# The work between the last attention unit and the expert stage, put in another order

### What does this kernel compute?

```python
h = _layernorm(x) * (1 + ca) + sa
x = x + ga * attention(h)                       # 16 heads, window 128
h = _layernorm(x) * (1 + cb) + sb
xn = w_norm * h * rsqrt(mean(h * h) + 1e-6)     # 256 features
logits = xn @ w_router                          # 32 experts, top 4, capacity 128
sh = (silu(xn @ sw_gate) * (xn @ sw_up)) @ sw_down      # sw_*: 256x704, 704x256
out = x + gb * (experts(xn) + sigmoid(xn @ w_shared_gate) * sh)
```

### Which lines change?

- ScalarE loads the silu table and does the first silu, and VectorE its product, in the last step of the pipeline and no longer behind it. The silus 3 to 5 of pair 0 come after the last normalisation's square roots, so that the flush up to there has three function table loads where it had five.
- The last gate and up product of pair 0 is written to another bank (`U[2]`) and waits for `hidden` 1 instead of `hidden` 3. `hidden` 3 goes behind the normalised rows on VectorE.
- TensorE does the first three chunks of down tile 0 of pair 0 ahead of the transposes of the normalised rows, and the other three behind them, each with a wait of its own.
- The last chunk of every down tile, of all four pairs, has 96 rows in place of 64; GpSimd writes zeros to rows 64 to 95 of both operands once.

```diff
--- before.py
+++ after.py
@@ -20,6 +20,7 @@
 FR = FS - FB
+FW = 96
 NPAIR = B // 2
@@ -232,7 +233,9 @@
         def gu_banks(q, f):
-            return GU_FLUSH if (q, f) == (0, 1) else GU[f % 2]
+            if q == 0 and f in (1, FT - 1):
+                return GU_FLUSH if f == 1 else (XB, U[2])
+            return GU[f % 2]
@@ -278,8 +281,8 @@
         fin_done = [sem(f"fin_done{q}") for q in range(NPAIR)]
-        sw_hi_done, sw_lo_done, sh_ps, sg2_done, hs_done, dn_ps, shrow_done = (
-            sem(n) for n in ("sw_hi_done", "sw_lo_done", "sh_ps", "sg2_done", "hs_done", "dn_ps", "shrow_done"))
+        sw_hi_done, sw_lo_done, sh_ps, sg2_done, hs_done, dn_ps, shrow_done, pads = (
+            sem(n) for n in ("sw_hi_done", "sw_lo_done", "sh_ps", "sg2_done", "hs_done", "dn_ps", "shrow_done", "pads"))
@@ -659,6 +662,16 @@
+            def silu_of(q, f):
+                act.wait_ge(sh_ps, FT * q + (f + 1))
+                if f >= 2 or later(q):
+                    act.wait_ge(hs_done, FT * q + (f - 1))
+                gate, up = gu_banks(q, f)
+                if f < FT - 1:
+                    act.activation(sg2[:, f % 2, :], gate[:, :], ACT.Silu).then_inc(sg2_done, 1)
+                else:
+                    act.activation(sg2[0:FR, f % 2, :], up[FR:2 * FR, :], ACT.Silu).then_inc(sg2_done, 1)
...
             prepare_norm(0)
@@ -698,16 +711,9 @@
                 hooks(n)
...
-            def silu_of(q, f):
-                act.wait_ge(sh_ps, FT * q + (f + 1))
-                if f >= 2 or later(q):
-                    act.wait_ge(hs_done, FT * q + (f - 1))
-                gate, up = gu_banks(q, f)
-                if f < FT - 1:
-                    act.activation(sg2[:, f % 2, :], gate[:, :], ACT.Silu).then_inc(sg2_done, 1)
-                else:
-                    act.activation(sg2[0:FR, f % 2, :], up[FR:2 * FR, :], ACT.Silu).then_inc(sg2_done, 1)
+                if n == NU:
+                    act.preload_act_table_set("silu_and_others")
+                    silu_of(0, 0)
@@ -732,18 +738,16 @@
-            silu_of(0, 0)
             silu_of(0, 1)
...
             post_std(LAST, 0, 2)
-            silu_of(0, 3)
             post_squares(LAST, 0)
             post_squares(LAST, 1)
-            act.preload_act_table_set("natural_log_exp_and_others")
             post_rms(LAST)
-            silu_of(0, 4)
-            silu_of(0, 5)
+            act.preload_act_table_set("silu_and_others")
+            for f in range(3, FT):
+                silu_of(0, f)
             post_xnt(LAST, 0)
@@ -866,6 +870,11 @@
                 scatter(LAST - 1, c)
...
+            pool.wait_ge(y_ps, 2 * NPAIR)
+            pool.memset(hs[FR:FW, FT - 1, :], 0.0).then_inc(pads, 1)
+            pool.memset(swd[FR:FW, FT - 1, :], 0.0).then_inc(pads, 1)
+            pool.wait_ge(pads, 2)
@@ -1208,6 +1217,14 @@
+            def hidden(q, f):
...
+                fw = min(PN, FS - f * PN)
+                dve.wait_ge(sg2_done, FT * q + (f + 1))
+                if f == 0 and later(q):
+                    dve.wait_ge(dn_ps, TT * q)
+                dve.tensor_tensor(hs[0:fw, f, :], gu_banks(q, f)[1][0:fw, :], sg2[0:fw, f % 2, :], ALU.mult).then_inc(hs_done, 1)
...
             def shared_low(k):
@@ -1251,16 +1268,9 @@
                     hooks(n)
...
-            def hidden(q, f):
...
-                fw = min(PN, FS - f * PN)
-                dve.wait_ge(sg2_done, FT * q + (f + 1))
-                if f == 0 and later(q):
-                    dve.wait_ge(dn_ps, TT * q)
-                dve.tensor_tensor(hs[0:fw, f, :], gu_banks(q, f)[1][0:fw, :], sg2[0:fw, f % 2, :], ALU.mult).then_inc(hs_done, 1)
...
-            hidden(0, 0)
+                if n == NU:
+                    hidden(0, 0)
...
             post_gate(LAST, 0)
@@ -1271,9 +1281,9 @@
             post_h2(LAST, 1)
-            hidden(0, 3)
             post_xn(LAST, 0)
             post_xn(LAST, 1)
+            hidden(0, 3)
             hidden(0, 4)
@@ -1585,7 +1595,7 @@
                 if f >= 2 or later(q):
-                    pe.wait_ge(hs_done, FT * q + (f - 1))
+                    pe.wait_ge(hs_done, 2 if (q, f) == (0, FT - 1) else FT * q + (f - 1))
                 gate, up = gu_banks(q, f)
@@ -1594,19 +1604,23 @@
-            def down(q, t):
...
-                if t == 0:
+            def down(q, t, chunks=range(FT)):
...
+                if t == 0 and q > 0:
                     pe.wait_ge(hs_done, FT * (q + 1) - 1)
-                if t >= 2 or later(q):
+                if chunks[0] == 0 and (t >= 2 or later(q)):
                     pe.wait_ge(shrow_done, TT * q + (t - 1))
-                for f in range(FT):
-                    fw = min(PN, FS - f * PN)
+                for f in chunks:
+                    fw = PN if f < FT - 1 else FW
+                    if t == 0 and q == 0:
+                        pe.wait_ge(hs_done, f + 1)
                     if t == 0 and f == FT - 1:
                         pe.wait_ge(hs_done, FT * (q + 1))
+                        pe.wait_ge(pads, 2)
                     last = pe.matmul(DN[t % 2][:, 0:H], hs[0:fw, f, t * PN:(t + 1) * PN], swd[0:fw, f, :],
                                      start=(f == 0), stop=(f == FT - 1))
-                last.then_inc(dn_ps, 1)
+                if chunks[-1] == FT - 1:
+                    last.then_inc(dn_ps, 1)
@@ -1682,11 +1696,12 @@
                 gate_up(0, f)
+            pe.wait_ge(yg_done, 2 * NPAIR)
+            pe.wait_ge(ld_swd, 32)
+            down(0, 0, range(0, 3))
             post_xnt(LAST, 0)
-            pe.wait_ge(yg_done, 2 * NPAIR)
             post_xnt(LAST, 1)
-            pe.wait_ge(ld_swd, 32)
-            down(0, 0)
+            down(0, 0, range(3, FT))
             post_logits(LAST)
...
             post_prefix(LAST)

```

### What does the profiler show before the change?

One profiled execution on the slowest core, in us unless ns is written; L12 is line 12 of the kernel. 1 busy time (PEld: TensorE's weight loads), 2 busy tenths in 40 slices (PEclk: granted clock), 3 DMA queues, 4 the chain that ended last, 5 costly groups with the idle time before them and its releaser, 6 DMA issues.

```text
span 756.9 us, 12875 instructions
## 1 busy us (share of the span) xinstructions
PE 731.7 (97%) x4144; PEld 622.0 (82%) x4144; DVE 530.8 (70%) x1554; ACT 466.7 (62%) x1275; POOL 428.5 (57%) x337
## 2 busy tenths in 40 slices
PE   8799999999999999999999999999989999999997
PEld 7598889988899998889999888999867767777775
DVE  5898897689876868987686797778655224464374
ACT  5788868777986776798677678777553212222110
POOL 3545445454465588646558865655534527577356
PEclk9999999999999999999999999999998999999999
DMA  8960007600005011000501102050369669996762
GB/s 301 325 137 1 2 1 243 225 1 2 1 1 194 2 48 48 33 1 1 167 2 48 47 22 77 2 168 1 124 174 262 216 212 294 287 241 72 171 225 84
DMA packets 62418, 84.44 MB, mean 112 GB/s; under 512 B 6376, under 2 KB 50293, under 8 KB 62352
## 3 DMA queue, kind: packets, MB, share of 16 engines
q1 hardware_dynamic: 52240, 70.59, 30.1%
q0 software_dynamic: 7680, 8.95, 6.2%
q10 hardware_dynamic: 2432, 4.07, 1.5%
HBM read 54.81 MB, written 33.51 MB: 117 GB/s over the span
## 4 chain that ended last, share of the span: by engine, by line
PE 80%; DVE 11%; ACT 5%; issue 2%; DMA 1%; POOL 0%; ACTq 0%; DVEq 0%; POOLq 0%
PE PJ L1376 22%; PE OUT L1510 9%; PE U L1495 6%; PE U L1455 6%; PE U L1658 5%; PE U L1484 4%; PE OUT L1607 3%; PE U L1607 3%; PE U L1454 3%; PE U L1496 3%; PE U L1376 3%; PE OUT L1677 2%; PE XB L1677 2%; PE XB L1376 2%; ACT U L567 1%
## 5 line engine op out<-in xcount | busy, mean ns | idle before, releaser
L788 POOL TENSOR_TENSOR qsw<-qsw,sinT 128x512 f32<-128x512 f32 x95 | 125.5, 1321 | 167.6 <-ACT qsw L554 166.7
L1008 DVE CUSTOM_DVE_ANT_0 U<-U,mask 128x128 f32<-128x128 f32 (+1 forms) x256 | 86.6, 380 | 50.7 <-PE U L1455 50.3
L567 ACT ACTIVATE U<-U,nmax 128x128 f32<-128x128 f32 (+1 forms) x256 | 100.4, 393 | 32.2 <-DVE nmax L1008 31.7
L1376 PE MATMUL PJ<-hT_hi,w_hi 128*128 128x512 f32 x254 | 110.8, 436 | 1.1 <-issue 1.1
L1376 PE MATMUL PJ<-hT_lo,w_hi 128*128 128x512 f32 x254 | 100.4, 395 | 0.0
L1376 PE MATMUL PJ<-hT_hi,w_lo 128*128 128x512 f32 x254 | 100.1, 394 | 0.0
L792 POOL TENSOR_TENSOR qr<-qr,qsw 128x512 f32<-128x512 f32 x64 | 82.5, 1289 | 29.1 <-DVE qr L992 28.6
L799 POOL DMA_INDIRECT slot_rows<-xn,sidx x64 | 64.4, 1007 | 48.6 <-issue 13.7
L553 ACT ACTIVATE qsw<-PJ 64x512 f32<-64x512 f32 x96 | 57.0, 594 | 51.8 <-PE PJ L1376 42.4
L1510 PE MATMUL OUT<-wo_hi,oT_hi 128*128 128x256 f32 x256 | 82.9, 324 | 1.4 <-DVE wo_lo L1032 1.2
L1025 DVE TENSOR_TENSOR oT_lo<-U,oT_hi 128x256 fp32r<-128x256 f32 x128 | 54.2, 423 | 40.7 <-ACT oT_hi L574 40.5
(11 more groups left out here) (224 smaller groups left out, 1839.5 us busy)
## 6 DMA issues: line engine op xcount, KB each, us to landing
wgu<-in_dram SPq DMA_DIRECT2D x32, 352.0 KB, 9.7
expert_sum<-blank SPq DMA_DIRECT2D x3, 2176.0 KB, 17.5
slot_rows<-blank SPq DMA_DIRECT2D x1, 4624.0 KB, 26.4
late_sums<-expert_sum SPq DMA_DIRECT2D x9, 512.0 KB, 8.8
wd_a<-in_dram SPq DMA_DIRECT2D x12, 352.0 KB
wraw<-in_dram SPq DMA_DIRECT2D x8, 512.0 KB, 9.0
bcm<-mod_rows SPq DMA_DIRECT2D x8, 512.0 KB, 6.7
xe<-slot_rows ACTq DMA_DIRECT2D x10, 289.0 KB, 6.8
```

What stands on the lines that cost most here:

```text
L567: last = act.activation(U[n % 3][:, a:z], U[n % 3][:, a:z], ACT.Exp, scale=-1.0, bias=nmax[:, n % 4, j:j + 1], accum_out=rsum[:, n % 4, j: ...
L788: pool.tensor_tensor(pair3(qsw[:, n % NQSW, :]), pair3(qsw[:, n % NQSW, :]), both(sinT[:, :]), ALU.mult).then_inc(t2_done, 1)
L1008: last = dve.tensor_tensor_reduce(out=U[n % 3][:, a:z], in0=U[n % 3][:, a:z], in1=allowed, scale=-float(HD) ** -0.5, scalar=3.4e38, op0=AL ...
L1376: last = pe.matmul(out_ap, a(c), b_(c), start=(n == 0), stop=(n == len(steps) - 1))
```

### What were the times without the change?

| | us |
|---|---|
| median of 3 runs | 759.4 |
| lowest, highest | 758.58, 760.25 |
| the profiled execution | 758.73 |
| its span in the trace | 756.9 |
| TensorE (PE) matmuls busy in the span | 731.7 (97%) |
| VectorE (DVE) busy | 530.8 (70%) |
| ScalarE (ACT) busy | 466.7 (62%) |
| GpSimd (POOL) busy | 428.5 (57%) |

### What did the forecast say?

The prediction took TensorE time to bound the kernel from the flush to the end. It summed 5.9 (flush) + 2.7 (down tiles) - 0.4 (late expert rows) = 8.2 us, giving 751.2 us, range 749.0 to 754.6.

### Did it help?

Run time stayed within half a per cent, down by 0.42%.

| | before | changed |
|---|---|---|
| median, us | 759.39 (20 runs) | 757.36 (20 runs) |
| lowest to highest, us | 757.02 to 762.90 | 753.78 to 759.43 |
| the profiled execution, us | 758.73 | 757.21 |
| its span, us | 756.9 | 755.4 |
| TensorE busy in the span, us | 731.7 | 727.5 |

The ratio of the changed kernel to the kernel before is 0.9958, with a 95% interval of 0.9945 to 0.9971: faster by 2.2 to 4.2 us. The medians differ by 2.0 us, a little less than that. Forecast were 8.2 us, and the median lies above the forecast range of 749.0 to 754.6 us.

The account below looks back on a forecast made before the run.

Parts of the forecast that it names:

- The flush was forecast to be 5.9 us shorter: Flush: logits 4.7 us earlier by reordering, plus part of a possible 2.8 us from the clock; taken as 5.9 us.
- this term: Flush up to the logits: earlier products, fewer table loads and half a down tile ahead bring them from 575.1 to 570.4.
- the 2.8 that were named: Logits and second down tile: a clock that stays high would give up to 2.8 us more, less a short wait.
- another term: Down tiles everywhere: 96 rows avoid the pause, 0.18 us on each of some 15 tiles, 2.7 us.
- all but 0.4 us of this time reaches the experts: First experts: the expert rows, already 0.3 us late after pair 1, eat about 0.4 us of the gain.
- The rule that the chain of waits is nearly all TensorE: From the flush to the end: the chain is nearly all TensorE, so TensorE time is what counts; no separate size.
- The way named as the strongest to a slower kernel: Down tiles: pause stays, zeros behind GpSimd's scatters delay the split tile, clock falls earlier and longer; 761.5 us, slower 0.03.

### Why was the prediction wrong?

The main cause: the change takes some 10 us off TensorE's path, but the two places behind the flush where the kernel hands work over do not wait for TensorE alone. Places are counted here from the start of the second half of product 1 in the flush, which the change leaves as it was. TensorE was through with pair 1's shared expert 7.35 us earlier than before, but the expert rows, which GpSimd scatters and a transfer loads, were there only 3.9 us earlier. TensorE waited 3.4 us for them, and then ran at a granted clock of 0.64 for 8 us, which cost 2.4 us, so that 1.56 us were left. At the end of the kernel GpSimd's sums and store set the time, so that what TensorE saved in the last two pairs bought nearly nothing. The median went from 759.39 to 757.36 us.

Step by step:

- The flush was forecast to be 5.9 us shorter: 4.7 up to the logits from the reordered products and table loads, and 1.2 from a clock that stays high for part of the time. In the profiled execution it was 5.8 us shorter, up to the first product of pair 1, and that it came so near is in part luck. The logits came 4.9 us earlier, so this term held. Behind their start the clock gave 0.1 us in place of 1.2: the logits took 2.85 us against 2.95, and the second down tile 4.37 against 4.40, both times at a low clock. The rows of the kernel before would have allowed some 1.5 us there, not the 2.8 that were named. What filled the gap was 0.58 us from two shorter down tiles, which the forecast counted in another term, and 0.2 of smaller pieces. In three further traces with the same program up to there the logits ran at a lower clock (3.90 to 4.39 us), and the flush was 4.2 us shorter.
- A down tile without a 64-row chunk was forecast to be 0.18 us shorter; it is 0.39 us shorter (2.59 against 2.98 us). The term was mis-sized because the tile was held against twelve matmuls of the gate and up products (2.80 us), which are of another shape. The trace before had the better reading: a pause of 0.33 us ahead of the 64-row weight load and another ahead of the next 128-row one, in place of the few hundredths between equal loads. The Trainium skill, TensorEngine Tiling (Array Packing), section Key Properties, says that a change of the tiling mode drains TensorE; the two pauses and their disappearance with 96 rows agree with it.
- The step that failed most: that all but 0.4 us of this time reaches the experts. The expert rows were already 0.3 us late before, and this was read as a small fixed price. It was the sign that two paths ended there together: TensorE's, and that of GpSimd's sixteen scatters, their landing and a load of the rows. The first became 7.35 us shorter and the second 3.9. The last scatter is tied to TensorE's tiles and to GpSimd's 1.28 us for each; it was issued 6.6 us earlier, but the 3 MB of loads that nothing needs yet start where they did (41.25 us behind the common point, 41.46 before), and among them it landed in 4.85 us in place of 2.1. In four traces that keep these loads and the scatters' pace the rows were in 61.8 to 62.5 us behind the point, whether TensorE was ready for them after 58.5, 60.1 or 60.9 us. With the loads moved behind the expert rows the last scatter landed in 2.10 us, TensorE waited 0.5 us in place of 3.4, and the clock stayed at 1.00; the kernel as a whole then took 764.25 us, as the moved loads hold up the experts' weights. With the scatters freed from their pace the last one was issued 4.9 us earlier and took 6.80 us to land. So it is neither the pace nor the loads alone. The Trainium skill, DMA: Bandwidth & Descriptors, section Queues, rings and completion order, says that a DMA engine goes round robin between the queues that have work for it; the longer landings while loads are under way agree with that, though no run here shows the turns themselves.
- The clock was counted as a gain in the flush and not as a cost behind it. After TensorE idled for 3.4 us the clock was 0.64 from 612 to 620 us, which is 1.2 GHz for most of it, and the first two groups of expert products took 2.71 and 1.86 us in place of 1.45 and 1.19. In a kernel with 14 idle matmuls ahead of the first expert they took 1.45 and 1.19, and the median was 755.88 us; but TensorE came 1.6 us later to the experts in that trace, where the clock stayed up without idle matmuls too, so that their worth is not shown.
- The saving on the down tiles of pairs 2 and 3 (eight tiles, 3.1 us) was counted in full. Taking it back there moved the median only from 757.36 to 757.99 us (1.4 us by the ratios). In six traces in which all of GpSimd's last work is done and no load is moved, its store of 512 KB goes out 126.4 to 127.4 us behind the first scattered expert rows, with the saving or without; and in all eight the span ends 5.5 us behind that store, in the kernel before too. With one product of 2.42 us left out of GpSimd's last stage the store went out 2.2 us earlier and the span ended 2.2 us earlier; the median was 755.80 us, which is not clear of the spread. The rule that the chain of waits is nearly all TensorE misled here: the chain follows one path back from the last operation, and the last stores of two paths landed within some 0.2 us of each other before the change (TensorE's issued at 753.2 us and landing in 1.8, GpSimd's issued at 751.4 and landing in 3.4).
- The way named as the strongest to a slower kernel (the 96 rows keep the pause, the zeros delay the split tile) did not come: the two zero writes took 0.52 and 0.30 us and nothing waited for them.

What stays open: how often each kind of execution occurs over the runs. The lower clock at the first experts stood in the trace of the changed kernel and in that with one product less at the end, with waits of 3.4 and 4.0 us, and for a shorter time in that with the scatters freed from their pace (a wait of 1.9 us, a clock of 0.79). It did not stand in that with 64 rows in pairs 2 and 3, which has the same program up to there, had a slower flush and waited 1.8 us; there the first expert rows came 3.85 us earlier than before the change, and not 1.56. So the share of the clock in the median is known only from single traces.

### What carries over to other kernels?

Before counting a shorter path, look at each later place where it meets another one, and ask how much later the other one comes: a wait of 0.3 us that the trace shows there means that hardly any of the gain passes without a gain on the other path too. Idling that a faster stage causes in the next one can be paid for twice, once as the wait and once as the clock behind it. The same program can gain 5.8 us in one execution of a stage and 4.2 in the next, so a gain of a few us is not to be read from one trace. And a chain of waits that is 80% one engine does not say that the end is set by it: compare when each engine's last store goes out and lands, and over several runs with which of them the end moves.

### What was not expected of the hardware?

- The last chunk's row count cost more than its share: twelve matmuls took 2.98 us with 64 rows in the last two and 2.59 us with 96, though 96 rows are more work.
- A GpSimd scatter of 128 rows landed in 2.10 us with the DMA engines at a share of 0.03, and in 4.85 and 6.80 us with loads under way.
- VectorE's addition of a 128x256 tile took 0.42 us after GpSimd had ended and 0.77 us beside GpSimd's last operation, which is the same work.
- A faster stage gave a later start of the next one: with the logits at the high clock TensorE waited 3.4 us and the first expert rows were scattered 72.20 us behind the common point; with the logits at a lower clock it waited 1.8 us, kept its clock, and they were scattered after 69.91 us.
